# Splitting block 0, reordering block 1 and adding the bias rows in the gathers of an expert feed-forward kernel

### Which function is being tuned?

```python
Wi_b, bi_b, Wo_b, bo_b = Wi[expert_idx], bi[expert_idx], Wo[expert_idx], bo[expert_idx]
h = gelu(einsum('bsh,bhi->bsi', x, Wi_b) + bi_b[:, None, :], approximate=False)   # I = 1024
r = einsum('bsi,bih->bsh', h, Wo_b) + bo_b[:, None, :] + x                        # H = 256
mu, var = mean(r, -1), mean(square(r - mu), -1)
y = (r - mu) * rsqrt(var + 1e-12) * gamma[expert_idx] + beta[expert_idx]
```

### What was edited?

Block 0 is split except for one bank of its first product (`RAW_FIRST`) and two pairs of chunks of its second (`RAW_SECOND`); its second product goes through its parts in the order 0, 2, 1, 3. SyncE now issues the loads of block 0's wo and block 1's wi, behind the samples' x. ScalarE and VectorE get an order of their own for blocks 0, 1 and 2, in which both pieces of block 2's wi (and the first of block 1's wo) stand ahead of block 1's GELU. In the last block the wo splits and the last h split move forward. The bias rows are no longer in `params`: they are loaded into `xs` in full (256 KB for a block), and the gathers add the sample rows to them, so `residual` is gone. `MIN_BLOCKS` is E + 1, and the branches keep one form.

```diff
-    MIN_BLOCKS = E
+    MIN_BLOCKS = E + 1
...
+    RAW_FIRST, RAW_SECOND = 1, 2
+    WARM_UP = (5, 4, 3)
...
+        FIRST_ORDER = (0, 2, 1, 3)
...
+        def load_bo(eng, t, e):
+            if t >= X_RING:
+                eng.wait_ge(stored[t % X_RING], 4 * loads_of(t - X_RING, X_RING))
+            eng.dma_start(xs[:, t % X_RING, :, :].rearrange("p c h -> p (c h)"),
+                          bo[bass.ds(e, 1), :, :].rearrange("o p f -> (o p) f")).then_inc(bo_loaded[t % X_RING], 16)
...
         def load_x(pool, t):
-            if t >= X_RING:
-                pool.wait_ge(stored[t % X_RING], 4 * loads_of(t - X_RING, X_RING))
+            pool.wait_ge(bo_loaded[t % X_RING], loads_of(t, X_RING))
             for tile in range(2):
                 pool.indirect_dma_start(xs[:, t % X_RING, tile, :], None, xr.rearrange("o s h -> (o s) h"),
-                                        rows_of(t, tile)).then_inc(x_loaded[t % X_RING], 16)
+                                        rows_of(t, tile), compute_op=ALU.add).then_inc(x_loaded[t % X_RING], 16)
...
# SyncE
             load_xT(sp, 0, (0, 1))
+            for i in range(2):
+                a, z = i * IC // 2, (i + 1) * IC // 2
+                sp.dma_start(wo_in[:, 0, a:z, :].rearrange("p c h -> p (c h)"), wo[0, :, a * H:z * H],
+                             max_dma_last_dim=PIECE).then_inc(first_wo_loaded[i], 16)
+            load_first_wi(sp, 1)
             load_xT(sp, 1)
-            sp.wait_ge(first_wo_loaded[0], 16)
+            load_bo(sp, 0, 0)
+            load_params(sp, 0, 0)
             load_wi(sp, 2, 2)
+            load_wo(sp, 1, 1)
             load_xT(sp, 2)
-            load_wo(sp, 1, 1)
-            load_params(sp, 0, 0)
+            load_bo(sp, 1, 1)
             load_params(sp, 1, 1)
+            load_wo(sp, 2, 2)
+            load_bo(sp, 2, 2)
             load_params(sp, 2, 2)
-            load_wo(sp, 2, 2)
...
# GpSimd
-                if has:
-                    residual(t)
...
             load_x(pool, 0)
-            pool.wait_ge(wi_loaded[2], 16)
             load_x(pool, 1)
-            for t in range(MIN_BLOCKS - 2):
+            root(0, 0)
+            root(0, 1)
+            load_x(pool, 2)
+            load_x(pool, 3)
+            for t in range(2, MIN_BLOCKS - 2):
                 iteration(t, True)
...
# ScalarE, blocks 0 and 1
-            for q in range(BANKS):
-                gelu(0, q)
+            wi_high(0, 0)
+            x_high(0)
+            wi_high(0, 1)
+            gelu(0, 0)
+            h_high(0, 0)
+            gelu(0, 1)
+            h_high(0, 1)
+            wo_high(0, 1)
+            gelu(0, 2)
+            h_high(0, 2)
+            gelu(0, 3)
+            h_high(0, 3)
             wi_high(1, 0)
             x_high(1)
             wi_high(1, 1)
-            for t in range(1, MIN_BLOCKS - 1):
+            wi_high(2, 0)
+            wi_high(2, 1)
+            wo_high(1, 0)
+            deviations(0, 0)
+            gelu(1, 0)
+            h_high(1, 0)
+            x_high(2)
+            gelu(1, 1)
+            h_high(1, 1)
+            deviations(0, 1)
+            wo_high(1, 1)
+            gelu(1, 2)
+            h_high(1, 2)
+            gelu(1, 3)
+            h_high(1, 3)
+            for t in range(2, MIN_BLOCKS - 1):
                 iteration(t, True)
...
# VectorE, one iteration
+            def iteration(t, has_next):
+                if t >= 3:
                     centre(t - 2, 1)
-                    h_low(t - 1, 3)
+                h_low(t - 1, 3)
+                if t >= 3:
                     wo_low(t - 1, 1)
                 if has_next:
                     wi_low(t + 1, 0)
-                if has:
-                    h_low(t, 0)
-                if t >= 2:
+                else:
+                    wo_low(t, 0)
+                h_low(t, 0)
+                if t >= 3:
                     finish(t - 2, 1)
                 if has_next:
                     x_low(t + 1)
-                if t >= 1:
-                    centre(t - 1, 0)
-                if has:
-                    h_low(t, 1)
+                else:
+                    wo_low(t, 1)
+                centre(t - 1, 0)
+                h_low(t, 1)
                 if has_next:
                     wi_low(t + 1, 1)
-                if has:
                     wo_low(t, 0)
-                    h_low(t, 2)
-                if t >= 1:
-                    finish(t - 1, 0)
+                h_low(t, 2)
+                finish(t - 1, 0)
+                if not has_next:
+                    h_low(t, 3)
...
# TensorE
-            for part in range(4):
+            for part in FIRST_ORDER:
                 second_product(0, part)
```

More of the change, by code:

```diff
@@ L79, in expert_ffn @@
         xs = sb("xs", [P, X_RING, 2, H])
[L80 to L83, removed]
+        h_hi = sb("h_hi", [P, 2, IC, N], FP32R)
+        h_lo = sb("h_lo", [P, 2, IC, N], FP32R)
+        h_first = sb("h_first", [P, max(1, 2 * RAW_SECOND), N])
         r = sb("r", [P, 2, H])
@@ L129, in expert_ffn @@
         idx_loaded = sem("idx_loaded")
+        bo_loaded = [sem(f"bo_loaded{i}") for i in range(X_RING)]
         wi_loaded = [sem(f"wi_loaded{i}") for i in range(WI_RING)]
@@ L149, in expert_ffn @@
         wi_lo_done = sem("wi_lo_done")
-        wo_hi_done = sem("wo_hi_done")
+        wo_hi_done = [sem(f"wo_hi_done{i}") for i in range(2)]
         wo_lo_done = [sem(f"wo_lo_done{i}") for i in range(2)]
@@ L169, in expert_ffn, with wi_piece, wo_piece, wo_count @@
         block = ctx.enter_context(nc.Block())
-        def wi_piece(piece):
-            return piece * IC // 2, (piece + 1) * IC // 2
+        def wi_piece(t, piece):
+            return (2 * RAW_FIRST if t == 0 and piece == 0 else piece * IC // 2), (piece + 1) * IC // 2
         def wi_count(t, piece):
-            return 2 * (t - 1) + piece + 1
+            return 2 * t + piece + 1
+        def wo_piece(t, piece):
+            return (2 * RAW_SECOND if t == 0 and piece == 0 else piece * IC // 2), (piece + 1) * IC // 2
+        def wo_count(t, piece):
+            a, z = wo_piece(0, piece)
+            return t + (a < z)
+        FIRST_ORDER = (0, 2, 1, 3)
+        def sums_count(t, tile):
+            return 4 * t + (FIRST_ORDER.index(2 * tile + 1) if t == 0 else 2 * tile + 1) + 1
+        def h_count(t, q):
+            return q + 1 - RAW_SECOND + BANKS * t
         def flat(tile, i, chunks):
@@ L211, in slot, with load_first_wi @@
             return xs[(j % 2) * S:(j % 2 + 1) * S, t % X_RING, j // 2, :]
+        def load_first_wi(eng, t):
+            half = IC // 2 * HC * P
+            for i in range(2):
+                eng.dma_start(flat(wi_in, t, (i * IC // 2, (i + 1) * IC // 2)), wi[t, :, i * half:(i + 1) * half],
+                              max_dma_last_dim=PIECE).then_inc(first_wi_loaded[t][i], 16)
         def load_wi(eng, t, e):
             if t == WI_RING:
-                eng.wait_ge(preact_ready, BANKS)
-            elif t > WI_RING:
+                eng.wait_ge(preact_ready, RAW_FIRST)
+            if t >= WI_RING:
                 eng.wait_ge(wi_lo_done, wi_count(t - WI_RING, 1))
@@ L223, in load_wo @@
         def load_wo(eng, t, e):
-            if t > WO_RING:
+            if t == WO_RING:
+                eng.wait_ge(sums_part, 4)
+            if t >= WO_RING:
                 for piece in range(2):
-                    eng.wait_ge(wo_lo_done[piece], t - WO_RING)
-            if t == WO_RING or t > WO_RING and RAW_BANKS:
-                eng.wait_ge(sums_part, 4 * (t - WO_RING) + 4)
+                    eng.wait_ge(wo_lo_done[piece], wo_count(t - WO_RING, piece))
             eng.dma_start(wo_in[:, t % WO_RING, :, :].rearrange("p c h -> p (c h)"),
@@ L267, in store, with from_block @@
                     stored[t % X_RING], 16)
-        def from_block(eng, n, t, iteration, end, jump_first=False):
+        def from_block(eng, n, t, iteration, end):
             if t == MAX_BLOCKS:
                 end(t)
[L275 to L282, removed]
             else:
@@ L288, in from_block @@
                     iteration(t, t + 1)
-                    from_block(eng, n, t + 1, iteration, end, jump_first)
+                    from_block(eng, n, t + 1, iteration, end)
                     eng.nop()
@@ L296, in with_next @@
                 end(t + 1)
[L297 to L305, removed]
             else:
@@ L318, in _ @@
             sp.wait_ge(idx_loaded, 16)
-            sp.dma_start(first_bias[:, :, :], par[0:2, :, 3 * H:3 * H + IC].rearrange("e p c -> p e c")).then_inc(first_bias_loaded, 16)
+            sp.dma_start(first_bias[:, :, :], par[0:2, :, 2 * H:2 * H + IC].rearrange("e p c -> p e c")).then_inc(first_bias_loaded, 16)
             sp.wait_ge(samples_ready, 1)
             load_xT(sp, 0, (0, 1))
+            for i in range(2):
+                a, z = i * IC // 2, (i + 1) * IC // 2
+                sp.dma_start(wo_in[:, 0, a:z, :].rearrange("p c h -> p (c h)"), wo[0, :, a * H:z * H],
```

(183 more changed lines are left out.)

83 lines of the change are left out of this document (35 added, 48 removed).

### What did one profiled run look like?

One profiled execution on the slowest core, in us unless ns is written; L12 is line 12 of the kernel. 1 busy time (PEld: TensorE's weight loads), 2 busy tenths in 40 slices (PEclk: granted clock), 3 DMA queues, 4 the chain that ended last, 5 costly groups with the idle time before them and its releaser, 6 DMA issues.

```text
span 129.6 us, 2713 instructions
## 1 busy us (share of the span) xinstructions
PE 115.4 (89%) x866; PEld 111.2 (86%) x866; DVE 96.1 (74%) x185; ACT 91.2 (70%) x180; POOL 62.0 (48%) x84
## 2 busy tenths in 40 slices
PE   6969999999979957999999999999999999994900
PEld 6757888899879957999999999999999999994800
DVE  2410006929978999999999999999999977946560
ACT  3100559169949989999999999999999867960100
POOL 4032008682079288576936747584494034202220
PEclk9999999999999999999999999999999999999995
DMA  2799999998007998996898799889863110110211
GB/s 91 273 278 309 400 402 417 411 414 323 13 3 167 396 384 197 379 384 211 303 377 297 159 351 366 235 313 386 274 208 157 48 43 5 35 40 0 51 51 48
DMA packets 15511, 29.81 MB, mean 230 GB/s; under 512 B 2240, under 2 KB 9152, under 8 KB 15488
## 3 DMA queue, kind: packets, MB, share of 16 engines
q1 hardware_dynamic: 13344, 23.84, 52.2%
q10 hardware_dynamic: 1280, 3.35, 7.6%
q0 software_dynamic: 864, 2.36, 6.1%
HBM read 27.18 MB, written 2.36 MB: 228 GB/s over the span
## 4 chain that ended last, share of the span: by engine, by line
PE 67%; DVE 11%; ACT 7%; issue 5%; DMA 3%; POOL 2%; SPq 1%; DVEq 0%; POOLq 0%; ACTq 0%
PE sums_ps L817 9%; PE sums_ps L758 9%; PE sums_ps L757 9%; PE preact L784 9%; PE preact L758 8%; PE preact L757 8%; PE preact L781 7%; PE sums_ps L810 5%; DMA xT_in<-x_columns 3%; ACT preact L491 3%; DVE wo_r L628 3%; DVE h_lo L640 2%; PE preact L737 2%; ACT h_hi L500 2%; DVE r L647 2%
## 5 line engine op out<-in xcount | busy, mean ns | idle before, releaser
L817 PE MATMUL sums_ps<-wo_r,h_lo 128*128 128x256 f32 x128 | 36.4, 285 | 5.1 <-DVE wo_r L628 5.1
L784 PE MATMUL preact<-xT_r,wi_lo 128*128 128x256 f32 x128 | 36.3, 284 | 0.0
L757 PE MATMUL sums_ps<-wo_r,h_hi 128*128 128x256 f32 x128 | 36.1, 282 | 0.0
L757 PE MATMUL preact<-xT_r,wi_hi 128*128 128x256 f32 x128 | 36.1, 282 | 0.0
L758 PE MATMUL preact<-xT_r,wi_hi 128*128 128x256 f32 x128 | 36.0, 282 | 0.0
L758 PE MATMUL sums_ps<-wo_r,h_hi 128*128 128x256 f32 x128 | 36.0, 281 | 0.0
L259 POOL DMA_INDIRECT xs<-x_rows,row_of x18 | 20.3, 1126 | 18.5 <-DMA wi_in<-w_in 8.6
L817 PEld LDWEIGHTS sums_ps<-wo_r,h_lo 128*128 128x128 f32 x128 | 24.1, 188 | 5.8 <-issue 5.8
L622 DVE TENSOR_TENSOR wi_lo<-wi_in,wi_hi 128x1024 fp32r<-128x1024 f32 x16 | 19.4, 1220 | 12.8 <-ACT wi_hi L460 12.8
L393 POOL TENSOR_SCALAR var_eps<-deviation 128x1 f32<-128x1 f32 x17 | 5.8, 342 | 39.0 <-ACT squares L508 38.9
L640 DVE TENSOR_TENSOR h_lo<-preact,h_hi 128x512 fp32r<-128x512 f32 x32 | 21.9, 684 | 3.2 <-ACT h_hi L500 3.1
(11 more groups left out here) (70 smaller groups left out, 131.2 us busy)
## 6 DMA issues: line engine op xcount, KB each, us to landing
wo_in<-w_out SPq DMA_DIRECT2D x8, 1024.0 KB, 6.3
wi_in<-w_in SPq DMA_DIRECT2D x7, 1024.0 KB, 8.4
params<-vectors SPq DMA_DIRECT2D x9, 388.0 KB, 8.6
y_rows<-xs SPq DMA_DIRECT2D x35, 64.0 KB, 2.7
xT_in<-x_columns SPq DMA_DIRECT2D x34, 64.0 KB, 6.3
wi_in<-w_in ACTq DMA_DIRECT2D x4, 512.0 KB, 5.9
wo_in<-w_out ACTq DMA_DIRECT2D x2, 512.0 KB, 5.1
xs<-x_rows,row_of POOLq DMA_INDIRECT x18, 4.3
```

The lines of the kernel that those rows point to most:

```text
L757: nc.tensor.matmul(columns, weight, parts[:, 0, :], start=False, stop=False)
L784: nc.tensor.matmul(columns, wi_lo[:, t % 2, c, k, :], xT_r[:, t % 2, k, 0, :], start=(k == 0), stop=False)
L817: nc.tensor.matmul(columns, h_lo[:, t % 2, c, tokens], wo_r[:, t % 2, c, 0, :], start=(c == 0), stop=False)
```

### What were the times without the change?

| | before |
|---|---|
| median of 3 runs | 129.43 us (128.06 to 129.66) |
| span of the profiled execution, first to last instruction | 129.6 us |
| TensorE busy in the span | 115.4 us (89%) |
| VectorE busy | 96.1 us (74%) |
| ScalarE busy | 91.2 us (70%) |
| GpSimd busy | 62.0 us (48%) |
| moved by DMA | 29.81 MB, mean 230 GB/s |

### What did the forecast say?

TensorE was taken to set the pace, busy throughout 51 to 115 us; start 1.7, passage 2.4 and end 1.5 gave 5.6 us less, 0.5 kept back: 129.43 - 5.1 is 124.3 us, range 122.0 to 128.0.

### Faster or slower?

The kernel now needs 5.3% more time.

| | before | after |
|---|---|---|
| median | 129.55 us (128.06 to 130.33, 4 runs) | 136.67 us (135.31 to 137.76, 4 runs) |
| ratio to before | | 1.053, 95% interval 1.042 to 1.064 |
| span of the profiled execution | 129.6 us | 133.2 us, its own time 135.31 us |
| GpSimd waits for bias rows | none | 38.0 us |
| longest wait of TensorE for VectorE | 1.7 us | 3.2 us |

The kernel became about 5% slower. Where a run has both, its time is 1.7 to 2.1 us above its span. The profiled execution of before (129.6 us) is therefore slower than any of its four timed ones, while that of after is its fastest: the two profiles differ by 3.6 us, the medians by 7.1.

The account below looks back on a forecast made before the run.

Parts of the forecast that it names:

- I keep back 0.5 us for later gathers: Gathers after the start: 0.5 us held back from the 5.6 us gain, since they also wait for 256 KB bias rows.
- Block 0 ends near 23.8 instead of 25.48: Start: splitting most of block 0's two products ends the block 1.7 us earlier.
- the 6.3 us of the forecast: Block 0's second product: half stays raw (3.46 us), half is split (2.86 us), together 6.3 us instead of 6.91.
- The passage should leave about 1 us idle: TensorE from 25.48 to 51 us: idle time falls from 3.4 to about 1 us, 2.4 us won.
- The named danger: Blocks 0 and 1: first gather waits behind 3 MB of weights, 3 us new idle, 127.5 us; within 2% 0.20, slower 0.08.
- 1.5 us won at the end: Last second product: its 1.7 us wait for wo's low parts mostly goes, as they come before the last centring.
- the rest of the end stays: End of the kernel, apart from the last second product's wait for wo's low parts: no change in time.

Follow-up runs that it names:

- both repairs: Changed kernel with gathers from block 3 on issued one block later and block 0's bias rows loaded ahead of wo and the second wi: 127.36 us, ratio 0.989.

### Why was the prediction wrong?

It forecast 124.3 us, from 129.43, by three gains: at the start (block 0 split), in the passage from block 0 to the stretch where TensorE is always busy, and at the end. Measured were 136.67 us.

The main cause: a block's bias rows, 256 KB, must land before the gather that adds to them, and GpSimd, which executes in order, stood 38.0 us for these landings, 19.8 of them from 36 us on, with the roots of earlier blocks behind the gathers. VectorE then waited 12.3 us for roots, ahead of splits for TensorE. With the gathers issued one block later on GpSimd and every byte kept, the ratio to the kernel before fell from 1.053 to 1.010 (0.999 to 1.021); with the whole bias part taken back, all other edits kept, it was 1.003 (0.997 to 1.010). The Trainium skill, page "PSUM — Partial Sum Buffer", section "Engine vs sequencer instructions", says that the queues of ScalarE, VectorE and GpSimd are strictly first in, first out; the trace agrees, with a root that needed 0.57 us held behind a gather that idled 4.10 us for its bias rows.

- **The step that failed: "I keep back 0.5 us for later gathers", which also wait for bias rows of 256 KB per block.** That wait was named, but priced as a small delay of the gathers alone. The cost was what stood behind them in GpSimd's order: about 5.6 us, the difference that later gathers made. The extra traffic itself did nothing that could be seen: with late gathers TensorE was busy in all of 50 to 100 us at a DMA share of 0.95 and more. That each gather was asked for two blocks ahead looked like slack, but its bias rows are issued only in the same iteration, behind 1 MB of wi and the x columns, and take a median of 8.8 us to land.
- **"Block 0 ends near 23.8 instead of 25.48": right in kind, too small.** Block 1's first matmul starts at 22.2 us after, 25.1 before: 2.9 us won, not 1.7. The second product took the 6.3 us of the forecast. What came on top was not in the forecast: TensorE's first matmul started 0.7 us earlier (8.70 against 9.38), and the unsplit first bank took 2.7 us, not 3.8. With the bias part taken back the same split let block 1 start at 20.1 us. But nothing of the gain was left one block later: block 2's first matmul started at 31.26 us after, at 31.00 before.
- **"The passage should leave about 1 us idle": wrong.** TensorE waited 3.2 us in one piece and then ran at the lower clock, 1.4 us more. The named danger (the first gather behind its bias rows, the deviation holding ScalarE ahead of the GELU) is what happened, but it was priced at 3 us, without the clock, and as the unlikely way. With block 0's bias rows loaded ahead of the weights the ratio fell from 1.053 to 1.024, about 3.8 us; block 2 began 2.3 us earlier (28.95 against 31.26), the wait was 0.8 us, and the clock stayed at 1.00. A part of the step would have failed in any case: with the bias part taken back there was still a wait of 2.3 us, and with late gathers and the first bias rows early one of 2.4 us, each with the lower clock behind it, because block 1's GELU stands behind weights in flight.
- **"1.5 us won at the end": it was there in part, and was given back.** Before, the last wait of TensorE, for the wo split, was 1.7 us; in the changed kernel there are two from 100 us on, 1.0 us together, and with late gathers none from 60 us to the last matmul. But from the last matmul to the end of the span it is 8.5 us after, 6.7 before (133.2 less 124.7, 129.6 less 122.9), and 8.2 to 8.6 us in all six variants of the changed kernel. The added time lies behind the issue of the last store: 5.3 us from there to the end after, 3.7 before. The change gives the last block a new place in the branches; whether that is the reason was not tried and stays open. So "the rest of the end stays" missed as well, by 1.8 us.

So even the best variant, with late gathers and the first bias rows early (127.36 us, ratio 0.989), stops 3 us short of the forecast: a 2.4 us wait of TensorE, a stretch at the lower clock behind it, and the longer end.

The rival explanation, that the order of block 1 with weight splits ahead of its GELU was at fault, fell: with the GELU put ahead again the changed kernel took 137.6 us, and the variant with both repairs 131.61 instead of 127.36 us. It took away one wait and made a longer one, 4.1 us, at the second wo split, which it also moved back. That the new orders as a whole cost nothing is shown by the 1.003 of the bias part taken back.

### What carries over to other kernels?

Before a wait is put into the stream of an in-order engine, list what stands behind it there, and ask for how long; here small roots behind a gather cost 5.6 us, and the bytes of the change nothing that could be seen. Issue an operation that waits for a load only when the load is sure to have landed, even if an earlier issue looks like prefetching. When TensorE must wait in a passage between stages, look also at the granted clock behind the wait, and price a long wait higher than its own length.

### What did the hardware show?

- The clock. After single waits of 2.0 and 2.3 us (bias part taken back), 2.4 us (late gathers and first bias rows early), 3.2 us (the changed kernel), 3.4 us (late gathers alone) and 4.1 us (block 1's GELU put first) the granted clock fell to its lower level, 0.50 to 0.53, for some 3 to 7 us; in the kernel before, with waits of 1.7 us at most, and with the first bias rows early alone (0.8 us), it stayed at 1.00 in these stretches. The Trainium skill, page "TensorE: Matmul & The Clock Gate", section "HAM oscillation — how this bites in real kernels", tells of a kernel whose every tile starts at the lower clock after a wait for data; these traces agree.
- The first bank. Its 8 matmuls took a median of 379 ns each with the bias part taken back and with both edits to loads and gathers, but 574 ns in the changed kernel and 634 ns with late gathers alone or the first bias rows early alone, so that block 1 started at 20.1 to 20.6 us or at 22.2. The granted clock reads 1.00 in all of these stretches; the cause stays open.
- The adding gather. The instruction took 1775 ns on average on GpSimd against 1126 ns for the overwriting one, its software queue sent 2592 packets for 2.36 MB against 864, and its median landing was 7.9 us against 4.3. With the bias part taken back and all else as in the changed kernel the overwriting gather had 1142 ns and 4.1 us. With the gathers issued later these prices did not show in the time.
